# Attention in a fused graph network: score products two heads at a time, value products four heads at a time, and a new order of steps

## The diff under test

A new step, pair, makes the scores of heads 2i and 2i + 1 together on TensorE, with their products in turn; VectorE's and ScalarE's score steps stay one head each. pv now multiplies four heads in one step, after every fourth head instead of every second. For it PT holds four heads instead of two, S four heads instead of three, and a DMA scratch area is set to 8192. The list STEPS is replaced by another one: the steps are the same but for pair and for half as many pv, in a new order throughout. Of the list only the opening is shown, old and new.

```diff
-SLOTS = 3
+SLOTS = 4
...
 STEPS = [
-    ("load_x", 0, 0), ("load_adj", 0, 0), ("load_first",), ("stats", 0, "in"), ("load_cols",), ("prep_copy", 0),
-    ("prep_bias", 0), ("norm", 0, "in"), ("gains",), ("load_ring",), ("load_second",), ("prep_mask", 0),
-    ("split", "w2", 1), ("first", "q0"), ("turn", 0, "in"), ("warm", 22), ("first_low", "k0"), ("first_low", "q0"),
-    ("turn_low", 0, "in"), ("first_low", "v0"), ("first", "k0"), ("first", "v0"), ("split", "w2", 0), ("fold_first",),
-    ("load_x", 1, 0), ("qk", 0, 0), ("qk_low", 0, 0), ("second",), ("score", 0, 0, 0), ("split", "w2", 2),
-    ("score", 0, 0, 1), ("fold_w1",), ("keeps", 0), ("score", 0, 0, 2), ("split", "w1", 0), ("stats", 1, "in"),
-    ("score", 0, 0, 3), ("turn_p", 0, 0, 0), ("split", "w1", 1), ("v", 0, 0), ("turn_p", 0, 0, 1), ("norm", 1, "in"),
...
+    ("load_x", 0, 0), ("gains",), ("stats", 0, "in"), ("first", "k0"), ("warm", 22), ("norm", 0, "in"), ("load_cols",),
+    ("turn", 0, "in"), ("turn_low", 0, "in"), ("load_first",), ("first_low", "k0"), ("load_adj", 0, 0),
+    ("first_low", "q0"), ("prep_copy", 0), ("fold_first",), ("first", "q0"), ("load_ring",), ("prep_bias", 0),
+    ("first", "v0"), ("qk", 0, 0), ("first_low", "v0"), ("load_second",), ("qk_low", 0, 0), ("second",), ("v", 0, 0),
+    ("load_adj", 1, 0), ("prep_mask", 0), ("pair", 0, 0, 0), ("score", 0, 0, 0), ("score", 0, 0, 1), ("load_x", 1, 0),
+    ("prep_copy", 1), ("split", "w2", 1), ("stats", 1, "in"), ("fold_w1",), ("pair", 0, 0, 1), ("norm", 1, "in"),
+    ("turn_p", 0, 0, 0), ("prep_bias", 1), ("score", 0, 0, 3), ("turn", 1, "in"), ("turn_p", 0, 0, 1),
...
@@ -279,7 +282,7 @@
         rec2 = [sb("rec2%d" % n, [P, RT]) for n in range(2)]
 
         S = sb("S", [P, SLOTS, RT, D])
-        PT = sb("PT", [P, 2, DC, D])
+        PT = sb("PT", [P, HPC, DC, D])
         nmax = sb("nmax", [P, SLOTS, RT])
         rsum = sb("rsum", [P, RT, H])
         rec = sb("rec", [P, RT, H])
@@ -333,7 +336,7 @@
 
         def counts(t):
 
-            return PT[:, :, :, :].rearrange("p a c d -> p (a c) d") if t.far else rc
+            return PT[:, 0:2, :, :].rearrange("p a c d -> p (a c) d") if t.far else rc
 
         def masks_of(t, s):
 
@@ -815,10 +818,10 @@
 
 
                 wait(turn_p_mm, "turn_p")
-                if h >= 2:
-
-                    after(pv_mm, ("pv", s, a, h // 2 * 2 - 1))
-                copy(flat(PT[:, h % 2, :, :]), bank[:, 2, :], turn_p_ok)
+                if h >= HPC:
+
+                    after(pv_mm, ("pv", s, a, (h // HPC - 1) * HPC + HPC - 1))
+                copy(flat(PT[:, h % HPC, :, :]), bank[:, 2, :], turn_p_ok)
 
             def up(s, j):
 
@@ -1077,7 +1080,7 @@
                 if h == 0:
                     masked()
 
-                wait(score_mm, "score", alone=True)
+                after(score_mm, ("pair", s, a, h // 2))
                 for r in range(RT):
                     e.tensor_tensor_reduce(S[:, h % SLOTS, r, :], halved(h % 2)[:, r, :], nbias[s][a][:, r, :], 1.0, 3.3e38,
                                            ALU.add, ALU.min, nmax[:, h % SLOTS, r:r + 1]).then_inc(score_max, 1)
@@ -1411,22 +1414,24 @@
                 need("v%d" % a)
                 by_row(7, "v%d" % a, int(a == 0)).then_inc(v_mm, 1)
 
-            def score(s, a, h):
-
-                c, p = h // HPC, h % HPC * HD
-                if h == 0:
+            def pair(s, a, i):
+
+                if i == 0:
 
                     wait(qk_lo, "qk_low", 4)
-                    if t.recent("recip_turn"):
-
-                        wait(recip_sb, "recip_turn")
-                if h >= 2:
-
-                    wait(score_max, "score", 2, 4)
+                if t.recent("score"):
+
+                    wait(score_max, "score", 2)
+                if i == 0 and t.recent("recip_turn"):
+
+                    wait(recip_sb, "recip_turn")
+                c = 2 * i // HPC
                 for r in range(RT):
-                    ins = mm3(halved(h % 2)[:, r, :],
-                              (qh[p:p + HD, s, c, r * P:r * P + P], ql[p:p + HD, s, c, r * P:r * P + P]),
-                              (kh[p:p + HD, s, c, :], kl[p:p + HD, s, c, :]))
+                    for n, (left, right) in enumerate(((qh, kh), (qh, kl), (ql, kh))):
+                        for one in (2 * i, 2 * i + 1):
+                            p = one % HPC * HD
+                            ins = e.matmul(halved(one % 2)[:, r, :], left[p:p + HD, s, c, r * P:r * P + P], right[p:p + HD, s, c, :],
+                                           start=n == 0, stop=n == 2)
                 ins.then_inc(score_mm, 1)
 
             def turn_p(s, a, h):
@@ -1443,7 +1448,7 @@
 
             def pv(s, a, h):
 
-                if h == 1:
+                if h == HPC - 1:
 
                     wait(v_ok, "v")
                     e.wait_ge(fold_ok, 5)
@@ -1451,10 +1456,11 @@
 
                         wait(heads_ok, "heads")
                 after(turn_p_ok, ("turn_p", s, a, h))
+                c = h // HPC
                 for k in range(DC):
-                    for one in (h - 1, h):
-                        c, p = one // HPC, one % HPC * HD
-                        ins = e.matmul(halved(3)[p:p + HD, c, :], V[:, s, k, one * HD:one * HD + HD], PT[:, one % 2, k, :],
+                    for j in range(HPC):
+                        p, one = j * HD, c * HPC + j
+                        ins = e.matmul(halved(3)[p:p + HD, c, :], V[:, s, k, one * HD:one * HD + HD], PT[:, j, k, :],
                                        start=k == 0, stop=k == DC - 1)
                 ins.then_inc(pv_mm, 1)
...
-    nc = _bacc.Bacc("TRN2", target_bir_lowering=False, num_devices=CORES)
+    nc = _bacc.Bacc("TRN2", target_bir_lowering=False, num_devices=CORES, dynamic_dma_scratch_size=8192)
```

More of the change, by code:

```diff
@@ L84 @@
-    ("score", 0, 0, 1), ("fold_w1",), ("keeps", 0), ("score", 0, 0, 2), ("split", "w1", 0), ("stats", 1, "in"),
-    ("score", 0, 0, 3), ("turn_p", 0, 0, 0), ("split", "w1", 1), ("v", 0, 0), ("turn_p", 0, 0, 1), ("norm", 1, "in"),
-    ("turn", 1, "in"), ("score", 0, 0, 4), ("turn_p", 0, 0, 2), ("pv", 0, 0, 1), ("split", "w1", 2),
-    ("turn_low", 1, "in"), ("score", 0, 0, 5), ("residual", 0, "in"), ("score", 0, 0, 6), ("turn_p", 0, 0, 3),
-    ("qk", 1, 0), ("turn_p", 0, 0, 4), ("score", 0, 0, 7), ("pv", 0, 0, 3), ("load_adj", 1, 0), ("v", 1, 0),
@@ L89 @@
[L89 to L118, removed]
@@ L124 @@
[L124 to L138, removed]
@@ L139 @@
-    ("gates_hid", 1, "zn"), ("store", 0), ("turn", 1, "in"), ("relu_low", 1), ("turn_low", 1, "in"), ("gates_out", 1),
-    ("gates", 1), ("heads", 0, 0), ("qk", 1, 0), ("cand", 1), ("heads_low", 0, 0), ("qk_low", 1, 0), ("v", 1, 0),
-    ("score", 1, 0, 0), ("proj", 0, "o0"), ("stats", 0, "mid"), ("turn_p", 1, 0, 0), ("score", 1, 0, 1),
-    ("norm", 0, "mid"), ("score", 1, 0, 2), ("turn_back", 1), ("turn_p", 1, 0, 1), ("stats", 1, "fin"),
-    ("centre", 1, "fin"), ("turn", 0, "norm"), ("score", 1, 0, 3), ("score", 1, 0, 4), ("turn_p", 1, 0, 2),
@@ L144 @@
-    ("turn_low", 0, "norm"), ("residual", 0, "mid"), ("pv", 1, 0, 1), ("up_low", 0, 0), ("up", 0, 0), ("up_low", 0, 1),
-    ("turn_p", 1, 0, 3), ("up", 0, 1), ("score", 1, 0, 5), ("pv", 1, 0, 3), ("down", 0, 0), ("keeps", 0),
-    ("turn_p", 1, 0, 4), ("up", 0, 2), ("turn_p", 1, 0, 5), ("score", 1, 0, 6), ("up_low", 0, 2), ("norm", 1, "fin"),
-    ("up_low", 0, 3), ("residual", 1, "in"), ("up", 0, 3), ("down", 0, 1), ("down", 0, 2), ("store", 1),
-    ("pv", 1, 0, 5), ("score", 1, 0, 7), ("down", 0, 3), ("mlp_sum", 0), ("turn_p", 1, 0, 6), ("turn", 0, "sum"),
@@ L149 @@
-    ("turn_low", 0, "sum"), ("turn_p", 1, 0, 7), ("recip", 1, 0), ("qk", 0, 1), ("qk_low", 0, 1), ("recip_turn", 1, 0),
-    ("pv", 1, 0, 7), ("v", 0, 1), ("heads", 1, 0), ("score", 0, 1, 0), ("heads_low", 1, 0), ("score", 0, 1, 1),
-    ("proj", 1, "o0"), ("turn_p", 0, 1, 0), ("score", 0, 1, 2), ("turn_p", 0, 1, 1), ("stats", 1, "mid"),
-    ("score", 0, 1, 3), ("score", 0, 1, 4), ("pv", 0, 1, 1), ("turn_p", 0, 1, 2), ("norm", 1, "mid"),
-    ("turn", 1, "norm"), ("keeps", 1), ("turn_p", 0, 1, 3), ("turn_low", 1, "norm"), ("up_low", 1, 0), ("up", 1, 0),
@@ L154 @@
-    ("up", 1, 1), ("up", 1, 2), ("turn_p", 0, 1, 4), ("up", 1, 3), ("down", 1, 0), ("score", 0, 1, 5),
-    ("score", 0, 1, 6), ("pv", 0, 1, 3), ("down", 1, 1), ("up_low", 1, 1), ("up_low", 1, 2), ("down", 1, 2),
-    ("up_low", 1, 3), ("down", 1, 3), ("residual", 1, "mid"), ("turn_p", 0, 1, 5), ("mlp_sum", 1), ("turn", 1, "sum"),
-    ("score", 0, 1, 7), ("pv", 0, 1, 5), ("turn_low", 1, "sum"), ("qk", 1, 1), ("turn_p", 0, 1, 6),
-    ("recip_turn", 0, 1), ("recip", 0, 1), ("qk_low", 1, 1), ("v", 1, 1), ("turn_p", 0, 1, 7), ("score", 1, 1, 0),
@@ L159 @@
-    ("score", 1, 1, 1), ("pv", 0, 1, 7), ("heads", 0, 1), ("residual", 0, "x2"), ("turn_p", 1, 1, 0),
-    ("score", 1, 1, 2), ("heads_low", 0, 1), ("score", 1, 1, 3), ("proj", 0, "o1"), ("stats", 0, "l1"),
```

(93 more changed lines are left out.)

35 lines of the change are left out of this document (12 added, 23 removed).

## The program it belongs to

```python
# 8 heads, HD = 32, 256 queries and 256 keys for each graph
scores = jnp.einsum('bhqd,bhkd->bhqk', q, k) / np.sqrt(HD) + bias
attn = jax.nn.softmax(scores, axis=-1)
out = jnp.einsum('bhqk,bhkd->bhqd', attn, v)
out = out.transpose(0, 2, 1, 3).reshape(b, s, d)
```

## Where the time went without the edit

| | before |
|---|---|
| time, median of 3 (lowest to highest) | 425.68 us (425.43 to 427.88) |
| the profiled execution: its own time, and the span of its slowest core | 426.49 us, 424.7 us |
| busy PE / VectorE / ScalarE / GpSimd | 379.9 / 248.6 / 211.0 / 170.2 us |
| mean granted TensorE clock of the slowest core | 0.948 of full speed |
| one masking operation of VectorE on half a head's scores (x128) | 421 ns |
| one exponential of ScalarE on half a head's scores (x128) | 500 ns |
| one full-array float32r product, 128 x 256 | 280 to 300 ns |

### Profiler output for the unedited kernel

One profiled execution on the slowest core, in us unless ns is written; L12 is line 12 of the kernel. 1 busy time (PEld: TensorE's weight loads), 2 busy tenths in 40 slices (PEclk: granted clock), 3 DMA queues, 4 the chain that ended last, 5 costly groups with the idle time before them and its releaser, 6 DMA issues. The chain is left out here.

```text
span 424.7 us, 7625 instructions; the slowest of 8 cores (417.6 to 424.7 us)
## 1 busy us (share of the span) xinstructions
PE 379.9 (89%) x2822; PEld 327.0 (77%) x2822; DVE 248.6 (59%) x689; ACT 211.0 (50%) x537; POOL 170.2 (40%) x196
## 2 busy tenths in 40 slices
...
## 3 DMA queue, kind: packets, MB, share of 16 engines
...
## 5 line engine op out<-in xcount | busy, mean ns | idle before, releaser
L811 ACT ACTIVATE S<-S,nmax 128x256 f32<-128x256 f32 x128 | 63.8, 500 | 45.5 <-DVE nmax L1082 45.3
L1082 DVE CUSTOM_DVE_ANT_0 S<-bank,nb 128x256 f32<-128x256 f32 x128 | 48.2, 421 | 49.1 <-PE bank L1261 44.8
L612 POOL TENSOR_TENSOR rstd<-rstd,power 128x2 f32<-128x2 f32 x20 | 15.3, 765 | 125.9 <-DVE rstd L1027 125.9
L781 ACT ACTIVATE PT<-bank 128x512 f32<-128x512 f32 x66 | 38.7, 589 | 33.9 <-PE bank L1441 24.1
L1441 PE MATMUL bank<-ident,S 128*128 128x128 f32 x256 | 43.8, 294 | 5.6 <-ACT S L811 3.1
L1124 DVE TENSOR_TENSOR hl<-hf,hh 128x512 fp32r<-128x512 f32 x31 | 28.8, 946 | 33.3 <-POOL hh L671 33.2
L1266 PE MATMUL bank<-tTh,WH 128*128 128x256 f32 x176 | 47.3, 300 | 0.8 <-ACT tTh L781 0.8
L1268 PE MATMUL bank<-tTh,WL 128*128 128x256 f32 x176 | 45.2, 288 | 0.0
L671 POOL TENSOR_SCALAR hh<-hf 128x512 fp32r<-128x512 f32 x31 | 20.4, 659 | 55.9 <-ACT hf L831 24.9
L1441 PEld LDWEIGHTS bank<-ident,S 128*128 128x128 f32 x256 | 30.0, 148 | 15.4 <-issue 5.5
L1259 PE MATMUL bank<-kh,qh 32*128 32x256 f32 x128 | 38.2, 343 | 2.6 <-DVE kl L1070 1.9
(11 more groups left out here) (256 smaller groups left out, 982.3 us busy)
## 6 DMA issues: line engine op xcount, KB each, us to landing
...
```

The costliest lines, as they stand in the source:

```text
L781: e.activation(dst, src, ACT.Copy).then_inc(done, 1)
L811: e.activation(S[:, h % SLOTS, r, :], S[:, h % SLOTS, r, :], ACT.Exp, bias=nmax[:, h % SLOTS, r:r + 1], scale=-1.0, accum_out=rsum[:, r, h ...
L1082: e.tensor_tensor_reduce(S[:, h % SLOTS, r, :], halved(h % 2)[:, r, :], nbias[s][a][:, r, :], 1.0, 3.3e38, ALU.add, ALU.min, nmax[:, h % S ...
```

## Forecast, written ahead of the run

The prediction took TensorE to bound the kernel. From 426 us it subtracted 36 us of TensorE work (20 for scores, 16 for values) and added 8 us of new waits, giving 398 us, range 387 to 411.

## Timing with the edit

New time over old: 0.9054, so faster.

| | after | before |
|---|---|---|
| time, median (lowest to highest) | 385.27 us (384.67 to 387.3) | 425.56 us (424.62 to 427.88) |
| ratio to before, 95% interval | 0.9054 (0.9005 to 0.9104) | |
| span of the profiled execution's slowest core | 383.3 us | 424.7 us |
| TensorE busy / idle on that core | 343.2 / 40.1 us | 379.9 / 44.8 us |
| mean granted TensorE clock of that core | 0.948 | 0.948 |

The kernel became 40.3 us faster. Busy time fell by 36.7 us. Idle time, which was forecast to grow by 8 us, fell by 4.7 us. The ratios and intervals of this document leave out executions in which one die was over 1% slower at a lower clock, or which took over 1.5% more than the fastest of the same kernel; medians count them where nothing else is said.

A forecast was written before the change was run, and what follows sets the result against it.

The forecast's parts named there:

- TensorE bounds the kernel: Whole kernel: TensorE is busy for 379.9 of 424.7 us, and score and value products lie on it in every attention layer.
- a pair of heads needs 0.92 us for its twelve score products: Score step: interleaved, twelve products need six slots, 0.92 us, against 1.27 us for neighbouring heads and 1.84 us for separated ones.
- The total of 20 us for scores: Score products of 32 pairs: 0.35 us saved per neighbouring pair, 0.92 us per separated pair, half of each kind assumed.
- sixteen value instructions would take the 1.0 us of eight: Value step: four column groups side by side put sixteen instructions into the 1.0 us that eight took.
- the term of 16 us: Value products: 16 groups of sixteen instructions, each in 1.0 us, save about 16 us.
- about 36 us leave TensorE: TensorE's work: the savings in scores and values together take some 36 us off it.
- new waits cost 8 us: TensorE's waits for both score banks and lumpier value products: a fifth of the gain, about 8 us, is lost.
- the forecast's remark that the work of VectorE and ScalarE fills a larger share: VectorE and ScalarE: their work is unchanged and fills a larger share, so not all of TensorE's gain becomes time.
- The step that failed: Final sum: time before less TensorE's gain plus new waits, 426 - 36 + 8 = 398 us.
- The way to the slower side (444 us): Score banks: uncovered reads make each of 32 pairs wait 1.7 us, 54 us in all; chance of slower 0.03.

## Review

### Why the prediction had the direction right and the gain too small

The main cause of the measured outcome is the new order of steps together with the tiling (products in other rows or columns of the array side by side), and the order is the larger part. The kernel with the new order and without tiling took 402.2 us against 425.9 us, 23.7 us of the 40.3. It still made the scores of two heads right after each other. Scores in turn and value products of four heads took 16.9 us more off, to 385.3 us. The larger buffers alone did nothing (426.5 us against 426.1). The time of each combination in us (the kernel before gave 425.6 to 427.0 us beside them):

| | head by head, values by two | values by four | scores by two | both |
|---|---|---|---|---|
| old order | 425.6 | 430.6 | not run | 430.3 |
| new order | 402.2 | 391.0 | 393.9 | 385.3 |

The new order tells its part by two numbers of its untiled run, each of the slowest core. TensorE was busy 9.8 us less, 8.4 us of it in score products, as they are now made in neighbouring pairs, which overlap in part anyway. It was idle 13.8 us less, of which some 4 us are work moved into the first wait. In the old order the tiling ended in idle time (67.8 us against 44.8 us) and in a lower mean clock (0.898 against 0.948), which together ate all that the shorter products gave.

The forecast took 36 us of products off TensorE, 20 for scores and 16 for values, added 8 us of new waits, and came to 398 us (387 to 411). Point by point:

- That TensorE bounds the kernel: right. It stays busy for 90% of the span.
- That a pair of heads needs 0.92 us for its twelve score products, in six slots of 0.12 us, instead of 1.27 us: right, the trace shows six lines of two products, 0.12 us apart. The total of 20 us for scores was right too: score products went from 53.4 to 32.5 us of busy time. Of these 20.9 us, 8.4 came with the pairs made one after the other and 12.5 with their products in turn. Undoing the second alone cost 13.8 us of TensorE's busy time but 5.8 us of the kernel's (391.0 for 385.3 us).
- That sixteen value instructions would take the 1.0 us of eight: right (1.0 us each step). For the term of 16 us, the value products went from 35.9 to 17.9 us of busy time. When separate value steps were put back into the kernel after, it was busy 14.8 us longer but took only 8.6 us more (393.9 for 385.3 us).
- That about 36 us leave TensorE: right, 36.7 us. In the new order the tiling is 26.9 us of it (370.1 to 343.2 us busy), and 9.8 us were gone without it.
- That new waits cost 8 us, as pairs wait for both score banks and value products come in larger lumps: the size is right for the tiling, the reason is mostly not. In the new order the tiling raised idle time from 31.0 to 40.1 us, by 9.1 us. But the waits for score banks went only from 2.5 to 2.6 us and those for the copies to PT from 5.4 to 5.8 us. The waits for rows that VectorE normalises grew from 5.3 to 9.3 us and those for the third layer's probabilities, which ScalarE makes, from 0.6 to 2.3 us. That fits the forecast's remark that the work of VectorE and ScalarE fills a larger share. That the size came out is in part luck.
- The step that failed: the sum began from the time of before and added those waits, 426 - 36 + 8, as if the new list left the idle time of before as it was. That list had a term of its own, 13.8 us less idle, and it was given none. So idle time was forecast to rise by 8 us and fell by 4.7 us, and these 12.7 us are the whole distance from 398 us to the measured 385.3 us, under the range's lower end of 387.
- The way to the slower side (444 us), each of the 32 pairs waiting 1.7 us for VectorE to have read both banks: it is real, but far below its 54 us. With the tiling in the old order these waits were 11.5 us in 7 places, in the new one 2.6 us in 5. What it left out is that TensorE's clock was lower there as well (0.898 for 0.948); the old order with the tiling took 430.3 us.

What stays open: the two value steps that were put back into the new order were placed by a plain rule, and a better place may make the order's share larger. In the old order, too, pairs and value steps were put in by a plain rule only, and the new order was not run with the small buffers. Which moves within the new list close the idle time was not tried. Paired scores alone in the old order weren't tried either, and that the low clock follows from the idle time is read from its place in the trace, not tested.
